# VectorE takes the last heads' sums before the down addition: a reordered queue in an attention and feed-forward kernel

## The chip, the cores and the metric

One core of one Trainium2 chip runs the kernel. The metric is the device time of one execution in microseconds (us), as the median of several runs. Four compute engines work side by side: TensorE (PE in the profile, its weight loads PEld), VectorE (DVE), ScalarE (ACT) and GpSimd (POOL). SyncE (SP) issues the DMA transfers. Each engine runs its own queue of instructions in order, and the queues meet only at semaphores.

## What is computed

64 batches of 128 tokens with 128 features go through one transformer layer: cross attention to 77 keys with 16 heads of 64, then a feed-forward part whose weights are rounded to -1, 0 or 1 and whose activations are rounded to 8 bits.

```python
def _act_quant(x):
    scale = 127.0 / jnp.clip(jnp.max(jnp.abs(x), axis=-1, keepdims=True), 1e-05)
    return jnp.clip(jnp.round(x * scale), -128.0, 127.0) / scale
def _bitlinear(x, w):
    return jnp.einsum('bsi,oi->bso', _act_quant(x), _weight_quant(w))
...
sim = jnp.einsum('bhid,bhjd->bhij', q, k) * SCALE
attn = jax.nn.softmax(sim, axis=-1)
out = jnp.einsum('bhij,bhjd->bhid', attn, v)
...
x = x + _L0_xattn_ref(_layernorm(x, axis=-1), ctx_768, Wq, Wk, Wv, Wo, bo)
h = _layernorm(x, axis=-1)
x = x + _bitlinear(jax.nn.silu(_bitlinear(h, w_gate)) * _bitlinear(h, w_up), w_down)
```

## The kernel before

Work is cut by batches. The four queues are written out by hand for a loop over steps `i` from 0 to 67. Step `i` makes the scores and the softmax of batch `i`, the attention output of batch `i - 1`, the second norm with gate and up of batch `i - 2`, the hidden rounding of batch `i - 3` and the down product of batch `i - 4`. Four batches form a group; `k = i % 4` is the place in the group. In each step up to 59 TensorE also makes four pieces of a table `g` (keys folded into the query weights) for the next group. ScalarE copies each piece out twice (`g_hi`, `g_full`), and GpSimd subtracts the copies into `g_lo` (L422, 128x308).

One step of one batch, as the steps of the prediction need it:

- TensorE makes the scores into three banks of `score_ps` (6, 6 and 4 heads; L1092, L1093, L1096). The banks also hold other things between two steps' scores: `y_ps` in bank 0, `x2t_ps` in bank 1, `down_ps` in bank 2, so the scores wait until these are read.
- VectorE takes maxima (L793), subtracts them (L800, `s_shifted`); ScalarE takes the exponential in two parts, heads 0 to 11 and 12 to 15 (L555, `exp_done`); VectorE sums both parts (`s_sum`, L804) and takes reciprocals (`s_reciprocal`, L809, `rcp_done`); GpSimd multiplies them in, again in two parts (L429). In GpSimd's queue this multiplication stands behind the fourth `g_lo` of the step.
- In the next step TensorE transposes the probabilities (L1050), ScalarE copies them (L518), and TensorE multiplies by the values (`project`, L1068). It then transposes `x2r`, the rounded input of the feed-forward part (L1106), and ScalarE copies that (L565) ahead of the second exponential.
- `add_y` (L822) and `add_down` (L833) on VectorE add the products of L1068 and L1118 to the running sums.
- The hidden part: ScalarE takes a tanh (`gate_tanh`, L587), VectorE makes the product (L715, L721) and its largest value (L726), and a step later rounds it (`h_round`, L742: 128x512 elements, SBUF to SBUF); ScalarE turns the rounded values into bf16 (`whole_h`, L581).

In the steps with `k` 1 and 2 VectorE also takes statistics of a later group's input (L659, L663) just ahead of `x2r` (L776).

Below, "tail n" is the end of VectorE's list in a step with `k = n`: first sums, `add_y`, first reciprocal and what follows them up to the end of the step. The next step begins with L746 (`x2_stats`) and L715 (`h_silu`).

Of the kernel before, what the change touches and what calls it, by code (L numbers as in the profile page):

```python
# [14 lines left out]
HEADS, HEAD_DIM = 16, 64  # L15
# [62 lines left out]
def runs(b):  # L78
    return 0 <= b < BATCHES
# [26 lines left out]
def build(nc, x_d, xt_d, ctx_d, wq_d, wk_d, wv_d, wo_d, bo_d, wf_d, vp_d, out_d):  # L106
    with ExitStack() as stack:
# [6 lines left out]
        def sem(name):  # L114
            return stack.enter_context(nc.semaphore(name))
# [132 lines left out]
        x2t_copied = sem("x2t_copied")  # L248
# [22 lines left out]
        y_added = sem("y_added")  # L271
        down_added = sem("down_added")
# [382 lines left out]
        def _(dve):  # L655
# [52 lines left out]
            def step(i, j, g, turn):  # L708
                k, p, q = j % GROUP, (j // GROUP) % 2, j % 2
                e, r = (j + 1) % 2, j % 2  # L710
                hidden, second, scores = runs(i - 3), runs(i - 2), runs(i)
# [26 lines left out]
                def h_round():  # L738
                    dve.wait_ge(hscale_done, i - 2)
                    if runs(i - 4):  # L740
                        dve.wait_ge(hw_done, i - 3)
                    dve.tensor_scalar(hr, hh, hscale[:, e:e + 1], ROUND, ALU.mult, ALU.add).then_inc(h_rounded, 1)  # L742
# [59 lines left out]
                def s_sum(n, h0, h1):  # L802
                    dve.wait_ge(exp_done, i * 2 + n + 1)
                    dve.tensor_reduce(out=rowsum[:, q, h0:h1], in_=prob[:, q, h0:h1, :], axis=AX.X,  # L804
                                      op=ALU.add).then_inc(sum_done, 1)

                def s_reciprocal(n, h0, h1):
                    dve.wait_ge(sum_done, i * 2 + n + 1)
                    dve.reciprocal(rowrcp[:, q, h0:h1], rowsum[:, q, h0:h1]).then_inc(rcp_done, 1)  # L809
# [15 lines left out]
                def add_down():  # L825
                    b = i - 4
                    if runs(b):
                        dve.wait_ge(down_ready, b + 1)
                        dve.wait_ge(ddeq_done, b + 1)
                        gb = b // GROUP  # L830
                        if b % GROUP == 0:
                            dve.wait_ge(out_free[gb % 2], (gb // 2 + 1) * 16)
                        dve.scalar_tensor_tensor(out_sb[:, gb % 2, b % GROUP, :], down_ps, ddeq[:, b % 2:b % 2 + 1],  # L833
                                                 x1[:, b % GROUP, :], ALU.mult, ALU.add).then_inc(down_added, 1)
# [78 lines left out]
                add_y()  # L913
                if scores:
                    s_reciprocal(0, 0, 12)
                add_down()
                if scores:
                    s_sum(1, 12, HEADS)
                if hidden:
                    h_round()  # L920
                if scores:
                    s_reciprocal(1, 12, HEADS)

            steps(step)

        @block.tensor
        def _(pe):
# [34 lines left out]
            def step(i, j, g, turn):  # L962
# [109 lines left out]
                def make_scores():  # L1072
                    if runs(i):
                        pe.wait_ge(xt_split, g + 1)
                        if i == 0:
                            pe.wait_ge(g0_split, HEADS)
                        if i >= 1:
                            pe.wait_ge(s_shifted, i * 2)
                        if runs(i - 2):
                            pe.wait_ge(y_added, i - 1)  # L1080
                        if runs(i - 3):
                            pe.wait_ge(x2t_copied, i - 2)
                        if runs(i - 5):
                            pe.wait_ge(down_added, i - 4)
                        at = 0
                        for c, heads in enumerate(S_HEADS):
                            cols = heads * KEYS
                            out = score_ps[:, c, 0:cols]
                            hi, lo = (t[:, p, k, at:at + cols] for t in (g_hi, g_lo))
                            if k == 0 and i >= GROUP:  # L1090
                                pe.wait_ge(g_copied, (g - 1) * HEADS + sum(S_HEADS[:c + 1]))
                            pe.matmul(out, xt_hi[:, p, k, :], hi, start=True, stop=False)  # L1092
                            pe.matmul(out, xt_lo[:, p, k, :], hi, start=False, stop=False)  # L1093
                            if k == 0 and i >= GROUP:
                                pe.wait_ge(g_split, (g - 1) * HEADS + sum(S_HEADS[:c + 1]))
                            last = pe.matmul(out, xt_hi[:, p, k, :], lo, start=False, stop=True)  # L1096
                            if c > 0:
                                last.then_inc(s_ready, 1)
                            at += cols
# [67 lines left out]
                if i < 2:  # L1167
                    make_scores()
# [5 lines left out]
                if i > 1:  # L1174
                    make_scores()
# [56 lines left out]
```

## Time and profile before

| what | value |
|---|---|
| runs | 684.49 us median of 3 (684.01 to 685.23) |
| profiled execution | 681.06 us, its span 679.5 us |
| TensorE matmuls busy | 636.8 us (94%) |
| VectorE busy | 609.7 us (90%) |
| ScalarE busy | 567.2 us (83%) |
| GpSimd busy | 495.4 us (73%) |

The span is the part of an execution between its first and last instruction that the profiler records; the 1.56 us between 679.5 and 681.06 lie around it. Busy is the time in which an engine has an instruction in work. A row of the timeline gives the start, the duration, the engine, the line, the operation with output and inputs, and in brackets how long the engine stood idle before it and who released it.

### The profile page before, as it was taken

How to read it: one execution, taken by the hardware profiler on the slowest of the kernel's cores; microseconds unless marked ns; L12 is line 12 of the kernel's file. 1: busy time of each engine (PE TensorE's matmuls, PEld its weight loads, DVE VectorE, ACT ScalarE, POOL GpSimd, SP SyncE). 2: the span in 40 equal slices, each digit the busy share in tenths (PEclk: the TensorE clock that was granted, in tenths of full speed). 3: DMA queues.
4: the chain of work that ended last, by engine and by line, in shares of the span. 5: the costliest groups of instructions: out<-in, count | busy, mean ns of one | idle time of the engine just before them, and what ended most of it. 6: DMA issues, size and time to landing. Idle time of an engine off the chain costs nothing.

```text
span 679.5 us, 15066 instructions
## 1 busy us (share of the span) xinstructions
PE 636.8 (94%) x4538; PEld 557.8 (82%) x4538; DVE 609.7 (90%) x1637; ACT 567.2 (83%) x1274; POOL 495.4 (73%) x778
## 2 busy tenths in 40 slices
PE   8799999999999999999999999999999999999763
PEld 7578889888888888888888888888888888887551
DVE  5948999999999999999999999999999999999995
ACT  5668889989888898989889898988989898887543
POOL 1557888797878878787977878787778878876340
PEclk9989999999999999999999999999999999999996
DMA  6455556455365645546564553656455464545210
GB/s 219 125 151 152 172 146 176 137 160 156 106 181 158 191 125 154 156 111 183 147 189 136 151 158 106 175 149 188 134 156 162 117 180 123 167 137 147 70 54 16
DMA packets 172303, 98.88 MB, mean 146 GB/s; under 512 B 5824, under 2 KB 165440, under 8 KB 172224
## 3 DMA queue, kind: packets, MB, share of 16 engines
q1 hardware_dynamic: 172224, 97.93, 50.5%
q8 instruction: 38, 0.62, 0.4%
q14 instruction: 41, 0.34, 0.2%
HBM read 53.34 MB, written 44.56 MB: 144 GB/s over the span
## 4 chain that ended last, share of the span: by engine, by line
PE 39%; ACT 17%; DVE 16%; POOL 14%; issue 11%; DMA 1%; SPq 0%; DVEq 0%; ACTq 0%
PE score_ps L1068 11%; POOL prob L429 10%; PE free_ps L1050 7%; POOL g_lo L422 4%; ACT prob L555 4%; ACT g_hi L502 3%; PE v_ps L1004 3%; ACT g_full L526 3%; PE v_ps L1006 2%; PE v_ps L1005 2%; ACT prob_t L518 2%; ACT vst L534 2%; DVE hbuf L721 2%; DVE hmax L726 2%; PE score_ps L1092 2%
## 5 line engine op out<-in xcount | busy, mean ns | idle before, releaser
L422 POOL TENSOR_TENSOR g_lo<-g_full,g_hi 128x308 fp32r<-128x308 f32 x240 | 196.3, 818 | 117.1 <-ACT g_full L526 117.1
L429 POOL TENSOR_TENSOR prob<-prob,rowrcp 128x924 f32<-128x924 f32 (+1 forms) x128 | 158.3, 1254 | 7.7 <-DVE rowrcp L809 7.7
L1068 PE MATMUL score_ps<-vp,prob_t 128*128 128x128 f32 (+1 forms) x1280 | 153.7, 275 | 4.2 <-DVE prob L800 4.2
L1068 PEld LDWEIGHTS score_ps<-vp,prob_t 128*128 128x128 f32 (+1 forms) x1280 | 147.9, 192 | 4.9 <-DVE prob L800 4.9
L518 ACT ACTIVATE prob_t<-free_ps 128x512 f32<-128x512 f32 (+1 forms) x192 | 95.8, 531 | 33.2 <-PE free_ps L1050 32.7
L804 DVE TENSOR_REDUCE rowsum<-prob 128x12 f32<-128x924 f32 (+1 forms) x128 | 100.7, 786 | 8.3 <-ACT prob L555 8.0
L793 DVE TENSOR_REDUCE rowmax<-score_ps 128x12 f32<-128x924 f32 (+1 forms) x128 | 101.0, 789 | 7.6 <-PE score_ps L1096 7.6
L555 ACT ACTIVATE prob<-prob,rstd 128x924 f32<-128x924 f32 (+1 forms) x128 | 103.1, 806 | 4.0 <-DVE prob L800 4.0
L1050 PE MATMUL free_ps<-ident,prob 128*128 128x128 f32 (+1 forms) x640 | 93.0, 275 | 12.9 <-POOL prob L429 12.7
L800 DVE TENSOR_TENSOR prob<-score_ps,rowmax 128x924 f32<-128x924 f32 (+1 forms) x128 | 101.0, 789 | 0.1
L534 ACT ACTIVATE vst<-v_ps 122x512 f32<-122x512 f32 (+1 forms) x158 | 95.3, 603 | 5.8 <-PE v_ps L1006 5.8
L1050 PEld LDWEIGHTS free_ps<-ident,prob 128*128 128x128 f32 (+1 forms) x640 | 68.9, 138 | 22.2 <-issue 13.9
L502 ACT ACTIVATE g_hi<-free_ps 128x308 fp32r<-128x308 f32 x120 | 50.8, 423 | 26.2 <-PE free_ps L938 26.1
L1004 PE MATMUL v_ps<-wp_hi,ctx_hi 96*122 96x512 f32 (+1 forms) x158 | 68.5, 433 | 3.6 <-ACT vst L534 3.6
L1092 PE MATMUL score_ps<-g_hi,xt_hi 128*128 128x462 f32 (+1 forms) x192 | 68.5, 357 | 0.7 <-DVE out_sb L833 0.7
L1093 PE MATMUL score_ps<-g_hi,xt_lo 128*128 128x462 f32 (+1 forms) x192 | 67.5, 352 | 0.0
L1096 PE MATMUL score_ps<-g_lo,xt_hi 128*128 128x462 f32 (+1 forms) x192 | 67.4, 351 | 0.0
L1006 PE MATMUL v_ps<-wp_hi,ctx_lo 96*122 96x512 f32 (+1 forms) x158 | 62.8, 398 | 0.0
L1005 PE MATMUL v_ps<-wp_lo,ctx_hi 96*122 96x512 f32 (+1 forms) x158 | 62.8, 397 | 0.0
L502 ACT ACTIVATE g_hi<-g_ps 128x308 fp32r<-128x308 f32 x124 | 53.2, 429 | 4.8 <-PE g_ps L938 4.8
L526 ACT ACTIVATE g_full<-g_ps 128x308 f32<-128x308 f32 x120 | 52.3, 436 | 0.0
L936 PE MATMUL g_ps<-ctx_hi,at_hi 96*128 96x308 f32 x124 | 49.0, 395 | 2.0 <-DVE g_lo L685 2.0
(119 smaller groups left out, 1534.5 us busy)
## 6 DMA issues: line engine op xcount, KB each, us to landing
vp<-vp_dram SPq DMA_DIRECT2D x64, 576.0 KB, 4.5
vp_dram<-vst SPq DMA_DIRECT2D x64, 308.0 KB
vp_dram<-vst SPq DMA_DIRECT2D x32, 256.0 KB
vp_dram<-vst SPq DMA_DIRECT2D x32, 180.0 KB
xt_in<-xt_dram SPq DMA_DIRECT2D x16, 256.0 KB, 4.4
x_in<-x_dram SPq DMA_DIRECT2D x16, 256.0 KB, 4.7
vp_dram<-vst SPq DMA_DIRECT2D x32, 128.0 KB
out_dram<-out_sb SPq DMA_DIRECT2D x16, 256.0 KB, 4.6
```

Source lines behind the costliest of these rows:

```text
L422: pool.tensor_tensor(lo, g_full[:, n % 2, :].rearrange("p (b k) -> p b k", b=GROUP), hi.bitcast(F32), ALU.subtract).then_inc(g_split, 1)
L429: pool.tensor_tensor(part, part, rowrcp[:, j % 2, h0:h1].unsqueeze(2) .broadcast_to([128, h1 - h0, KEYS]), ALU.mult).then_inc(p_ready, 1)
L502: act.activation(g_hi[:, p, :, h * KEYS:(h + 1) * KEYS], bank_[:, 0:GCOLS] .rearrange("p (b k) -> p b k", b=GROUP), ACT.Copy).then_inc(g_h ...
L518: act.activation(prob_t[:, c0:c1, :], PT_BANK[n][:, 0:(c1 - c0) * TOKENS] .rearrange("p (c t) -> p c t", t=TOKENS), ACT.Copy).then_inc(pt_ ...
L534: act.activation(vst[0:rows, n // 2, n % 2 * 512:(n % 2 + 1) * 512], SETUP[v_bank(tv * V_FILLS + f)][0:rows, :], ACT.Copy).then_inc(v_copi ...
L555: act.activation(part, part, ACT.Exp, scale=rstd1[:, p, k:k + 1]).then_inc(exp_done, 1)
L793: dve.tensor_reduce(out=mx, in_=ps, axis=AX.X, op=ALU.max).then_inc(max_done, 1)
L800: dve.tensor_tensor(pr, ps, mx_b, ALU.subtract).then_inc(s_shifted, 1)
L804: dve.tensor_reduce(out=rowsum[:, q, h0:h1], in_=prob[:, q, h0:h1, :], axis=AX.X, op=ALU.add).then_inc(sum_done, 1)
L1004: pe.matmul(out, hi, whi, start=True, stop=False)
L1050: last = pe.transpose(PT_BANK[n][0:P_ROWS[c], (c - c0) * TOKENS:(c - c0 + 1) * TOKENS], prob[:, 1 - q, :, :].rearrange("p h k -> p (h k)") ...
L1068: last = pe.matmul(y_ps, prob_t[0:P_ROWS[c], c, :], vp[0:P_ROWS[c], s, c, :], start=(c == 0), stop=(c == P_CHUNKS - 1))
```

## The change

In VectorE's list of a step, the second part of the sums and its reciprocal are moved up, ahead of the addition of the down product, and the rounding comes last. In the scores of TensorE, three waits that stood ahead of the first bank are each moved to the bank that they protect.

```diff
                 add_y()
                 if scores:
                     s_reciprocal(0, 0, 12)
-                add_down()
                 if scores:
                     s_sum(1, 12, HEADS)
+                if scores:
+                    s_reciprocal(1, 12, HEADS)
+                add_down()
                 if hidden:
                     h_round()
-                if scores:
-                    s_reciprocal(1, 12, HEADS)
...
-                        if runs(i - 2):
-                            pe.wait_ge(y_added, i - 1)
-                        if runs(i - 3):
-                            pe.wait_ge(x2t_copied, i - 2)
-                        if runs(i - 5):
-                            pe.wait_ge(down_added, i - 4)
                         at = 0
                         for c, heads in enumerate(S_HEADS):
                             cols = heads * KEYS
+
+                            if c == 0 and runs(i - 2):
+                                pe.wait_ge(y_added, i - 1)
+                            if c == 1 and runs(i - 3):
+                                pe.wait_ge(x2t_copied, i - 2)
+                            if c == 2 and runs(i - 5):
+                                pe.wait_ge(down_added, i - 4)
```

VectorE's queue before, the tail of one step in the middle of the kernel and the first rows of the next step:

```order
L809 RECIPROCAL rowrcp<-rowsum 128x12 [waits sum_done]
L833 SCALAR_TENSOR_TENSOR out_sb<-score_ps,ddeq,x 128x128 [waits ddeq_done,down_ready]
L804 TENSOR_REDUCE rowsum<-prob 128x4 [waits exp_done]
L742 TENSOR_SCALAR hbuf<-hbuf,hscale 128x512 [waits hw_done,hscale_done]
L809 RECIPROCAL rowrcp<-rowsum 128x4 [waits sum_done]
L746 BN_STATS bst<-x 128x6 [waits y_added]
L715 SCALAR_TENSOR_TENSOR hbuf<-hbuf,free_ps 128x512 [waits gate_tanh_done]
```

The same place of VectorE's queue in the changed kernel:

```order
L809 RECIPROCAL rowrcp<-rowsum 128x12 [waits sum_done]
L804 TENSOR_REDUCE rowsum<-prob 128x4 [waits exp_done]
L809 RECIPROCAL rowrcp<-rowsum 128x4 [waits sum_done]
L833 SCALAR_TENSOR_TENSOR out_sb<-score_ps,ddeq,x 128x128 [waits ddeq_done,down_ready]
L742 TENSOR_SCALAR hbuf<-hbuf,hscale 128x512 [waits hw_done,hscale_done]
L746 BN_STATS bst<-x 128x6 [waits y_added]
L715 SCALAR_TENSOR_TENSOR hbuf<-hbuf,free_ps 128x512 [waits gate_tanh_done]
```

The five instructions are the same; L833 has moved behind the two that concern the last four heads, the second L809 now stands directly behind the sum that it waits for, and L742 directly ahead of L746.

TensorE's queue in the changed kernel, the scores of the same step (one row per matmul; in the kernel before, the first row waits for all of x2t_copied, y_added, down_added, s_shifted and xt_split, and the fourth and seventh row for nothing):

```order
L1093 MATMUL score_ps<-g_hi,xt_hi 128x462 [waits y_added,s_shifted,xt_split]
L1094 MATMUL score_ps<-g_hi,xt_lo 128x462
L1097 MATMUL score_ps<-g_lo,xt_hi 128x462
L1093 MATMUL score_ps<-g_hi,xt_hi 128x462 [waits x2t_copied]
L1094 MATMUL score_ps<-g_hi,xt_lo 128x462
L1097 MATMUL score_ps<-g_lo,xt_hi 128x462
L1093 MATMUL score_ps<-g_hi,xt_hi 128x308 [waits down_added]
```

No matmul has moved; the wait for the down addition now stands ahead of the seventh matmul of nine.

## Rows read from the trace of the kernel before

**Rows 1.** One group: window, length, busy PE, PEld, DVE, ACT, POOL; clock, DMA share, GB/s.

```profile
310.16:349.46 39.30, 38.57 (x281) 34.15 (x280) 36.43 (x101) 35.12 (x81) 31.66 (x50) 1.00 0.54 154
```

**Rows 2.** Waits of the whole kernel: total us, times, longest us.

```profile
DVE out_sb L833 <- PE score_ps L1118: 28.7, 45, 2.7
...
PE score_ps L1092 <- DVE out_sb L833: 0.7, 4, 0.2
```

**Rows 3.** Timeline of VectorE, tail 2 of one group: start, duration, instruction.

```profile
331.63 0.22 DVE L809 RECIPROCAL rowrcp<-rowsum 128x12 f32<-128x12 f32 x1
331.76 0.28 DVE L833 SCALAR_TENSOR_TENSOR out_sb<-score_ps,ddeq,x 128x128 f32<-128x128 f32 x1
331.96 0.46 DVE L804 TENSOR_REDUCE rowsum<-prob 128x4 f32<-128x308 f32 x1
332.34 0.48 DVE L742 TENSOR_SCALAR hbuf<-hbuf,hscale 128x512 f32<-128x512 f32 x1
332.73 0.17 DVE L809 RECIPROCAL rowrcp<-rowsum 128x4 f32<-128x4 f32 x1
...
333.00 0.67 DVE L715 SCALAR_TENSOR_TENSOR hbuf<-hbuf,free_ps 128x512 f32<-128x512 f32 x1
```

**Rows 4.** Timeline of GpSimd behind tails 0, 1 and 2.

```profile
312.54 1.01 POOL L422 TENSOR_TENSOR g_lo<-g_full,g_hi 128x308 fp32r<-128x308 f32 x1 [1.68 <-ACT g_full L526]
...
322.09 0.79 POOL L422 TENSOR_TENSOR g_lo<-g_full,g_hi 128x308 fp32r<-128x308 f32 x1 [2.22 <-ACT g_full L526]
322.83 1.93 POOL L429 TENSOR_TENSOR prob<-prob,rowrcp 128x924 f32<-128x924 f32 x1
...
332.40 1.07 POOL L422 TENSOR_TENSOR g_lo<-g_full,g_hi 128x308 fp32r<-128x308 f32 x1 [1.35 <-ACT g_full L526]
```

**Rows 5.** Timeline of ScalarE: second exponential at tails 0 and 2, first at 348.35.

```profile
311.29 0.54 ACT L555 ACTIVATE prob<-prob,rstd 128x308 f32<-128x308 f32 x1
...
331.15 0.54 ACT L555 ACTIVATE prob<-prob,rstd 128x308 f32<-128x308 f32 x1
...
348.35 1.08 ACT L555 ACTIVATE prob<-prob,rstd 128x924 f32<-128x924 f32 x1
```

**Rows 6.** Timeline of VectorE, tail 0 of the same group.

```profile
312.43 0.48 DVE L742 TENSOR_SCALAR hbuf<-hbuf,hscale 128x512 f32<-128x512 f32 x1
...
313.09 0.68 DVE L715 SCALAR_TENSOR_TENSOR hbuf<-hbuf,free_ps 128x512 f32<-128x512 f32 x1
```

**Rows 7.** Timeline of VectorE around tail 1, from x2r to x2r.

```profile
319.63 0.32 DVE L776 TENSOR_SCALAR x2r<-score_ps,xscale 128x128 f32<-128x128 f32 x1
...
322.70 0.48 DVE L742 TENSOR_SCALAR hbuf<-hbuf,hscale 128x512 f32<-128x512 f32 x1
...
323.63 0.69 DVE L715 SCALAR_TENSOR_TENSOR hbuf<-hbuf,free_ps 128x512 f32<-128x512 f32 x1 [0.18 <-ACT hbuf L587]
...
330.17 0.32 DVE L776 TENSOR_SCALAR x2r<-score_ps,xscale 128x128 f32<-128x128 f32 x1
```

**Rows 8.** Timeline of TensorE: two transposes of x2r, and one of the probabilities.

```profile
320.35 0.27 PE L1106 MATMUL score_ps<-ident,x2r 128*128 128x128 f32 x1
...
330.64 0.30 PE L1106 MATMUL score_ps<-ident,x2r 128*128 128x128 f32 x1 [0.24 <-DVE x2r L776]
...
335.96 0.52 PE L1050 MATMUL free_ps<-ident,prob 128*128 128x128 f32 x3 [0.26 <-POOL prob L429]
```

**Rows 9.** Timeline of VectorE: the first sums that open tail 3 and the next tail 0.

```profile
339.60 1.12 DVE L804 TENSOR_REDUCE rowsum<-prob 128x12 f32<-128x924 f32 x1 [0.38 <-ACT prob L555]
...
349.46 1.12 DVE L804 TENSOR_REDUCE rowsum<-prob 128x12 f32<-128x924 f32 x1
```

**Rows 10.** Timeline of VectorE, then GpSimd, in step 60, which has no g_lo.

```profile
626.20 1.60 DVE L742 TENSOR_SCALAR hbuf<-hbuf,hscale 128x512 f32<-128x512 f32 x1
...
625.78 1.73 POOL L429 TENSOR_TENSOR prob<-prob,rowrcp 128x924 f32<-128x924 f32 x1 [1.48 <-DVE rowrcp L809]
627.96 0.70 POOL L429 TENSOR_TENSOR prob<-prob,rowrcp 128x308 f32<-128x308 f32 x1 [0.45 <-DVE rowrcp L809]
```

## The prediction, made before the run

> **What bounds the kernel now.** I read the busy time of one group of four steps first, then the list of waits, then the timelines of the four engines side by side over that group. The group takes 39.30 us, and TensorE is busy for 38.57 of them at the full clock (1.00, that is 2.4 GHz) [rows 1]. So TensorE's order of work sets the pace, and no reordering elsewhere can give more than its 0.73 us idle per group, some 10 us over 14 groups. The largest wait that the change touches is VectorE's wait for the down product: 28.7 us in 45 places [rows 2]. It looks like a prize, but VectorE waits there for an engine that is itself full.
>
> TensorE's idle time has two causes that matter here. Behind the step with `k = 2` the transpose of `x2r` waits 0.24 us for VectorE, and behind tails 0 and 2 the transposes of the probabilities wait for GpSimd (0.26 us in the second case) [rows 8]. GpSimd is late there by a short chain: transpose of `x2r`, ScalarE's copy and second exponential, `g_full`, `g_lo`, the two products with the reciprocals.
>
> The rows show one thing more, which decides the case. The rounding L742 and GpSimd's operations hold each other up. L742 takes 0.48 us, but in step 60 it takes 1.60: it begins at 626.20 while GpSimd's product runs from 625.78 to 627.51, and ends 0.29 us after it, at 627.80 [rows 10]. At tail 1 it is issued at 322.70 and ends at 323.18, 0.30 after `g_lo`'s end at 322.88 [rows 4, 7]. The other way round, at tails 0 and 2 L742 begins 0.11 and 0.06 us ahead of `g_lo`, keeps its 0.48, and `g_lo` takes 1.01 and 1.07 in place of 0.79 [rows 3, 4, 6]. So the one that is first goes on, and the other stands. The Trainium skill, page "SBUF — State Buffer", section "Who interferes with whom", states this as an exclusive lock on a port pair that GpSimd shares with VectorE's two-port modes, taken by whoever issues first, with the loser fully blocked; the trace agrees, with the 1.60 us. By that rule any lead decides, a tenth of a microsecond too, which would give the sum below.
>
> **The new tail, from tail 2, where nothing waits** [rows 3]. Starts now: first reciprocal 331.63, down addition +0.13, second sums +0.20, rounding +0.38, second reciprocal +0.39, L715 +0.27 (with L746 between). In the new order the second sums start 0.13 after the first reciprocal, at 331.76, if their exponential is done; it ends at 331.69 [rows 5]. The second reciprocal needs their result, so it can't overlap them as the rounding did: not before 331.76 + 0.46 = 332.22. Then the down addition +0.13 = 332.35 and the rounding +0.20 = 332.55. That is 0.21 later than now, and the order towards `g_lo` (332.40) turns round: the rounding comes 0.15 us behind it instead of 0.06 ahead. At tail 0 the exponential ends at 311.83 [rows 5], so the sums start at 311.86 and by the same steps the rounding at 312.65, 0.11 behind `g_lo`'s 312.54. This is no accident of one step: rounding and `g_lo` both follow from the end of the same exponential, by about 0.82 and 0.71 us.
>
> I take it that `g_lo` then wins. It runs its 0.79, and the rounding ends 0.30 behind it. **Tail 0:** 312.54 + 0.79 + 0.30 = 313.63; the next instruction may start 0.09 before that end (332.82 against 332.73) and L715 0.18 later (0.27 less the 0.09 of the reciprocal that is gone, an estimate from the same rows): 313.72 against 313.09 [rows 6], 0.63 us late. **Tail 2:** 333.19 + 0.30 + 0.09 = 333.58 against 333.00, 0.58 late.
>
> Where does this lateness go? VectorE has no idle time from L715 to `x2r` in any step, so it arrives there whole. After tail 0, `x2r` ends at 319.95 now, and its transpose starts at 320.35 [rows 7, 8]. The other transpose shows that 0.15 us must lie between them (330.49 to 330.64). So there is 0.25 us of slack, and 0.63 - 0.25 = **0.38 us** arrive on TensorE, once per group, in front of the product chain that sets the pace. After tail 2 no statistics are taken, and the first sums of tail 3 wait 0.38 us for the exponential [rows 9]. Of 0.58, 0.20 is left, which ends in tail 3's own wait for the down product: nothing.
>
> **Tail 1.** L715 waits 0.18 us for the tanh [rows 7], which ScalarE reaches by a full queue. The rounding, issued 0.38 earlier without the sums between, now stands behind `g_lo` until the same 323.18. The wait removed gives nothing. **Tail 3.** What VectorE gains (under 0.1 us, since the rounding is behind `g_lo` here too) ends at the next first sums, which start at 349.46, 0.03 behind the exponential's end at 349.43 [rows 5, 9]. That exponential stands behind copies of TensorE's transposes. Nothing again.
>
> **What GpSimd gets back.** Where `g_lo` goes first it isn't stretched (0.22 and 0.28 saved), but then the rounding steps in between it and the product, which at tail 1 takes 1.93 in place of 1.73 [rows 4, 10]: 0.20 lost. Net 0.02 at tail 0, hidden by the late `x2r`, and 0.08 at tail 2, which TensorE does wait for: -0.08 per group. By GpSimd's spans this is thin, and the Trainium skill ("Perfetto Trace Analysis", "GPSIMD Instruction") calls such spans unreliable and wants start-to-start spacing; at tail 1 that is 0.74 between `g_lo` and product, near the span's 0.79, so the reading stands.
>
> **The last four steps with scores (60 to 63).** VectorE never idles there. The rounding is stuck behind the first product in both orders and ends at 627.80; the reciprocal behind it is gone, so about 0.09 us per step are gained, 0.4 in all. It supposes that the rounding slips in between GpSimd's two products, as it does between `g_lo` and product at tail 1; if it doesn't, each step loses 0.70 less 0.09 instead [rows 10], 2.4 in all, which I keep for the range.
>
> **The split of the waits.** The scores wait 0.7 us in all for the down addition [rows 2], so there is nothing to gain. But the down addition now ends at about 332.35 + 0.28 = 332.63, so with the old place of the wait the first bank would be held up after tails 0 and 2. The third bank comes six matmuls after the first, so the split hides this. I cost it at 0, with a third of a microsecond for each of two tails per group if it weren't there.
>
> **Sum.** The tail 0 pattern with statistics behind it occurs 13 times (steps 4 to 52), tail 2's 14 times: 13 x 0.38 - 14 x 0.08 - 0.4 = 4.9 - 1.1 - 0.4 = +3.4 us. The profiled execution of 681.06 would take 684.5; the runs shown have a median 3.4 us above it, so I forecast 684.49 + 3.4 = 687.9 us, slower by 0.5%. A measurement of this kernel tells about 0.2%, 1.4 us.
>
> **Rivals.**
> - *The rounding still wins both races.* The leads of 0.11 and 0.15 are small, and the rows show outcomes only for leads of -0.06 and +0.42 of GpSimd. Then VectorE loses only 0.21 or so, inside its slack, but `g_lo` is held up by the rounding's later start, 0.22 at tail 0 and 0.21 at tail 2, and TensorE waits for that chain in both: 13.5 x 0.43 - 0.4 = +5.4, 689.9 us.
> - *Split outcome*: the rounding wins at tail 0, where its lag is smaller, and loses at tail 2: 13.5 x (0.22 - 0.08) - 0.4 = +1.5, 686.0 us.
> - *Faster.* The lateness doesn't reach TensorE after tail 0. The place is the transpose of `x2r` in the step with `k = 1`; the point is 0.25 us of slack. If the blocked rounding held VectorE up by less than that (the queue behind it going on beneath it, say), only GpSimd's savings were left: 13.5 x -0.10 - 0.4 = -1.8, 682.7 us. Against it: in step 60 nothing went on beneath.
> - *No change.* The waits freed in tails 1 and 3 find some use that I don't see and repay the loss: 684.5 us. For it speaks that all four queues are near full and small shifts are given back often.
>
> **Chances.** Forecast 0.50, both races won by the rounding 0.12, split 0.13, faster 0.12, no change 0.13. Slower: the first two and most of the split, 0.70; same 0.17; faster 0.13. The range of 8 in 10 goes from 683.0, between the faster case and none, to 691.0, which takes in the bad case with the last steps' loss. Given slower, 685.9 to 691.0.
>
> **What would show it.** L742 of about 0.9 to 1.0 us behind tails 0 and 2, `g_lo` of 0.79 everywhere, and L581 on ScalarE now waiting for L742 there. The transpose of `x2r` waiting some 0.3 us for VectorE behind tail 0. The down product's wait nearly gone in tail 1 and 3, and L715's wait for the tanh longer. The group at about 39.6 us. Wrong would be: L742 of 0.48 with `g_lo` of 1.0 (the first rival), or a transpose of `x2r` that doesn't wait.

## The result: slower by 0.6%, and the profile after

The changed kernel takes 688.54 us (median of 4 runs, 688.19 to 690.03) against 684.68 us of the kernel before (4 runs, 684.01 to 685.23). The ratio is 1.0061 (95% interval 1.0043 to 1.0078), some 4 us slower. The forecast was 687.9, slower by 0.5%.

The profiled execution of the changed kernel is the slowest of its four, 690.03 us with a span of 688.4, so its span can't be compared with 679.5 as a whole. By the starts of the first sums in steps 4 and 60, steps 4 to 60 took 550.06 us before and 553.85 after: +3.79. The last three steps up to step 63 took 29.57 and 29.38: -0.19. The rest of the 8.9 us lies at both ends: 2.6 us ahead of step 4 and 2.7 behind step 63. Part of it is TensorE's clock. Here are two stretches of 2 us of the changed kernel, columns as in [rows 1]:

```profile
50.00:52.00 2.00, 2.00 (x7) 1.78 (x6) 0.21 (x1) 0.27 (x1) 1.48 (x3) 0.50 0.99 284
666.00:668.00 2.00, 2.00 (x13) 1.93 (x12) 1.41 (x7) 1.35 (x3) 0.57 (x3) 0.50 0.00 0
```

The granted clock is 0.50 there (1.2 GHz). In the kernel before it is 1.00 from 50 to 52 us, and also from 660 to 662, in the same step as the second stretch. It doesn't belong to the change. The kernel with VectorE's old order and the waits split, one of the experiments below, has the half clock at both places in its profiled execution:

```profile
50.00:52.00 2.00, 2.00 (x7) 1.73 (x6) 0.00 (x0) 0.61 (x2) 1.23 (x3) 0.50 0.45 111
660.00:662.00 2.00, 2.00 (x11) 1.77 (x12) 1.93 (x6) 0.64 (x2) 0.92 (x3) 0.50 0.00 0
```

Two kernels with the new order have 1.00 at one of them (the rounding to every second element from 50 to 52 us, the rounding off the port from 660 to 662). It differs from one execution to the next in either order, and the profiled execution of the kernel before, at 681.06 us, is shorter than any of its other executions on record. The median moved by 3.9 us, which the steps in between explain without it.

One group, the one that [rows 1] shows for the kernel before (steps 28 to 32), now takes 39.63 us; TensorE's busy time has hardly changed (38.78 against 38.57), VectorE's has risen from 36.43 to 38.36:

```profile
314.85:354.48 39.63, 38.78 (x281) 34.18 (x280) 38.36 (x101) 34.95 (x81) 31.56 (x50) 1.00 0.53 151
```

VectorE in tail 0 of that group, to be read against [rows 6]; the second exponential (ScalarE's L555) starts at 316.00 and lasts 0.54:

```profile
316.58 0.47 DVE L804 TENSOR_REDUCE rowsum<-prob 128x4 f32<-128x308 f32 x1 [0.28 <-ACT prob L555]
317.09 0.18 DVE L809 RECIPROCAL rowrcp<-rowsum 128x4 f32<-128x4 f32 x1
317.19 0.35 DVE L833 SCALAR_TENSOR_TENSOR out_sb<-score_ps,ddeq,x 128x128 f32<-128x128 f32 x1
317.46 0.87 DVE L742 TENSOR_SCALAR hbuf<-hbuf,hscale 128x512 f32<-128x512 f32 x1
...
318.46 0.67 DVE L715 SCALAR_TENSOR_TENSOR hbuf<-hbuf,free_ps 128x512 f32<-128x512 f32 x1
```

GpSimd at the same place, against the first row of [rows 4]:

```profile
317.26 0.79 POOL L422 TENSOR_TENSOR g_lo<-g_full,g_hi 128x308 fp32r<-128x308 f32 x1 [1.67 <-ACT g_full L526]
318.01 1.92 POOL L429 TENSOR_TENSOR prob<-prob,rowrcp 128x924 f32<-128x924 f32 x1
```

The order of the two has turned round. `g_lo` starts 0.20 ahead of L742 and takes its own 0.79; L742 takes 0.87 in place of 0.48 and ends at 318.33, 0.28 behind `g_lo`'s end. From the end of the exponential to L715 it was 1.26 us (311.83 to 313.09), now it is 1.92 (316.54 to 318.46). VectorE does not show as idle in this: **the stall stands inside the duration of L742**. What it does downstream is seen on TensorE. The transposes of `x2r` in the steps with k = 1 and k = 2, against [rows 8], where only the second one waited:

```profile
325.45 0.30 PE L1107 MATMUL score_ps<-ident,x2r 128*128 128x128 f32 x1 [0.26 <-DVE x2r L776]
...
335.76 0.30 PE L1107 MATMUL score_ps<-ident,x2r 128*128 128x128 f32 x1 [0.26 <-DVE x2r L776]
```

By the starts of these transposes the loss can be placed. From the step with k = 0 to the one with k = 1 it was 9.54 us (310.81 to 320.35) and is 9.93 (315.52 to 325.45):

```profile
310.81 0.27 PE L1106 MATMUL score_ps<-ident,x2r 128*128 128x128 f32 x1
...
315.52 0.27 PE L1107 MATMUL score_ps<-ident,x2r 128*128 128x128 f32 x1
```

From the list of waits after:

```profile
ACT hw L581 <- DVE hbuf L742: 24.3, 33, 1.5
PE score_ps L1107 <- DVE x2r L776: 10.0, 27, 2.6
DVE hbuf L715 <- ACT hbuf L587: 5.8, 18, 0.8
PE free_ps L1050 <- POOL prob L429: 5.8, 29, 0.8
DVE out_sb L833 <- PE score_ps L1119: 3.8, 3, 2.7
```

and the same waits before:

```profile
PE free_ps L1050 <- POOL prob L429: 12.7, 33, 2.9
ACT hw L581 <- DVE hbuf L742: 7.3, 5, 1.5
PE score_ps L1106 <- DVE x2r L776: 6.3, 14, 2.6
DVE hbuf L715 <- ACT hbuf L587: 5.0, 18, 0.8
```

VectorE's wait for the down product fell from 28.7 us [rows 2] to 3.8. That is 25 us of waiting removed from the second busiest engine, and the kernel became slower: the busy time that took its place (1.93 us per group) holds the stalls and no more work. The x2r wait is the one that grew in front of TensorE: 13 more times, 3.7 us more. ScalarE's wait for the rounding grew by 17 us, but from step 8 to 56 the rows show TensorE waiting only for `x2r` (0.54 us per group, 0.28 before) and for GpSimd's product (0.35, 0.49 before), so no part of it arrives there.

### The profile page after: what moved, and what is told of

Same layout as the page of the kernel before. It is cut to its first block, busy times and chain, and to the rows that moved or that the text cites. A ratio compares the mean times of both kernels' runs of the same rounds, so it can differ in the third digit from the quotient of the medians.

```text
span 688.4 us, 15035 instructions
## 1 busy us (share of the span) xinstructions
PE 642.7 (93%) x4538; PEld 562.6 (82%) x4538; DVE 636.6 (92%) x1637; ACT 564.8 (82%) x1274; POOL 494.9 (72%) x778
## 4 chain that ended last, share of the span: by engine, by line
PE 36%; DVE 25%; issue 16%; ACT 13%; POOL 8%; DMA 1%; DVEq 0%; SPq 0%; ACTq 0%
PE score_ps L1068 9%; POOL prob L429 6%; PE free_ps L1050 5%; ACT prob L555 4%; DVE hbuf L721 3%; DVE hmax L726 3%; DVE hbuf L742 2%; PE v_ps L1004 2%; DVE prob L800 2%; PE v_ps L1005 2%; PE v_ps L1006 2%; DVE rowmax L793 2%; POOL g_lo L422 2%; ACT g_hi L502 2%; PE score_ps L1107 2%
## 5 line engine op out<-in xcount | busy, mean ns | idle before, releaser
L422 POOL TENSOR_TENSOR g_lo<-g_full,g_hi 128x308 fp32r<-128x308 f32 x240 | 189.6, 790 | 124.0 <-ACT g_full L526 123.9
L429 POOL TENSOR_TENSOR prob<-prob,rowrcp 128x924 f32<-128x924 f32 (+1 forms) x128 | 164.0, 1300 | 5.9 <-DVE rowrcp L809 5.9
L555 ACT ACTIVATE prob<-prob,rstd 128x924 f32<-128x924 f32 (+1 forms) x128 | 102.9, 804 | 4.1 <-DVE prob L800 4.1
L581 ACT ACTIVATE hw<-hbuf 128x512 bf16<-128x512 f32 x64 | 40.7, 636 | 25.9 <-DVE hbuf L742 24.3
L742 DVE TENSOR_SCALAR hbuf<-hbuf,hscale 128x512 f32<-128x512 f32 x64 | 55.8, 871 | 0.0
```

The costliest lines, as they stand in the source:

```text
L422: pool.tensor_tensor(lo, g_full[:, n % 2, :].rearrange("p (b k) -> p b k", b=GROUP), hi.bitcast(F32), ALU.subtract).then_inc(g_split, 1)
L429: pool.tensor_tensor(part, part, rowrcp[:, j % 2, h0:h1].unsqueeze(2) .broadcast_to([128, h1 - h0, KEYS]), ALU.mult).then_inc(p_ready, 1)
L555: act.activation(part, part, ACT.Exp, scale=rstd1[:, p, k:k + 1]).then_inc(exp_done, 1)
```

## The experiments

Theory: the new order lets GpSimd's `g_lo` begin ahead of the rounding, the two can't run at the same time, and VectorE's lateness reaches TensorE behind tail 0 alone, through `x2r`. Main rival: it is the new order itself (the reciprocal that waits for its own sum, the late down addition) that costs, equally in every tail. "Group" is the mean of the twelve groups from step 8 to step 56, by the starts of the first sums. The kernel before was run again beside the others, and each ratio is to those runs.

| kernel | median us | ratio to the kernel before (95%) | group us |
|---|---|---|---|
| before | 684.37 to 684.88 | | 39.33 |
| changed | 688.54 | 1.0061 (1.0043 to 1.0078) | 39.61 |
| new order with k = 0 only | 689.18 | 1.0078 (1.0059 to 1.0096) | 39.70 |
| new order with k = 1, 2, 3 | 682.75 | 0.9975 (0.9965 to 0.9986) | 39.21 |
| rounding ahead of the down addition | 684.48 | 1.0004 (0.9991 to 1.0017) | 39.32 |
| rounding to every second element | 688.20 | 1.0061 (1.0047 to 1.0076) | 39.61 |
| changed, statistics late | 713.27 | 1.0420 (1.0399 to 1.0442) | 41.56 |
| before, statistics late | 679.36 | 0.9929 (0.9912 to 0.9946) | 38.96 |
| new order, waits not split | 691.59 | 1.0106 (1.0088 to 1.0124) | 39.82 |
| split alone | 683.99 | 0.9993 (0.9979 to 1.0007) | 39.29 |
| changed, rounding off the port | 681.61 | 0.9960 (0.9945 to 0.9974) | 39.35 |
| before, rounding off the port | 677.98 | 0.9909 (0.9891 to 0.9926) | 39.11 |
| changed, statistics late, off the port | 676.27 | 0.9890 (0.9868 to 0.9912) | 39.00 |
| rounding in GpSimd's gap | 669.70 | 0.9793 (0.9776 to 0.9811) | 38.56 |

**Which tail costs.** Each of the first two kernels keeps the split of the waits and chooses the order by step:

```diff
+                if k == 0:
+                    if scores:
+                        s_sum(1, 12, HEADS)
+                    if scores:
+                        s_reciprocal(1, 12, HEADS)
+                    add_down()
+                    if hidden:
+                        h_round()
+                else:
+                    add_down()
+                    if scores:
+                        s_sum(1, 12, HEADS)
+                    if hidden:
+                        h_round()
+                    if scores:
+                        s_reciprocal(1, 12, HEADS)
```

The second kernel has `k != 0` in the first line.

> The new order of VectorE only in steps with k = 0, the old order in the others; waits split as in the changed kernel. The port theory (the rounding falls behind g_lo and VectorE's lateness reaches TensorE only behind tail 0, where statistics follow) expects the whole loss here: 13 x 0.38 = +4.9 us against the kernel before, 0.1 less for step 60, so a ratio of about 1.007, no less than the changed kernel, with the x2r transpose in steps k = 1 waiting some 0.25 us for VectorE. The rival that each reordered tail costs the same on VectorE (the reciprocal that now stalls behind its own sum, some 0.1 us each) expects a quarter of the changed kernel's loss: +1 us, ratio 1.0015.

> The new order only in steps with k = 1, 2 and 3, the old one with k = 0. The port theory expects a small gain: 14 x 0.08 for GpSimd's unstretched g_lo behind tail 2 and 0.3 in the last steps, -1.4 us against the kernel before, ratio 0.998, though L742 takes some 0.86 us in three tails of four. The rival of an equal cost per tail expects three quarters of the loss: +3 us, ratio 1.004.

The reordering of one tail in four costs 0.78%, no less than the whole change. The reordering of the other three gains 0.25%. The two together, +0.53%, are near the changed kernel's +0.61%. The rival of an equal cost per tail is out by both signs.

**Is it the order of L742 and `g_lo`?** The next kernel swaps two neighbours of the changed kernel:

```diff
+                if hidden:
+                    h_round()
                 add_down()
-                if hidden:
-                    h_round()
```

> The changed kernel with one swap: the rounding (L742) ahead of the down addition (L833), so that it is issued some 0.2 us earlier. Sums and reciprocal still stand directly behind each other, the down addition is later than ever. The port theory expects L742 to begin about 0.08 us ahead of g_lo behind tails 0 and 2, to keep its 0.48 us there, and g_lo to be stretched to about 1.0: VectorE is then only 0.2 us late, inside its slack, and the time is that of the kernel before within 0.2%, ratio 1.000. The rival that the stalled reciprocal or the late down addition is what costs expects the loss to stay: ratio 1.005 to 1.006. If a lead of 0.08 is not enough for the rounding, the first theory expects the changed kernel's time too, but then L742 stays at 0.86 us.

The time is that of the kernel before. VectorE, then GpSimd, in tail 0 of a group in this kernel:

```profile
313.64 0.18 DVE L809 RECIPROCAL rowrcp<-rowsum 128x4 f32<-128x4 f32 x1
313.73 0.48 DVE L742 TENSOR_SCALAR hbuf<-hbuf,hscale 128x512 f32<-128x512 f32 x1
314.12 0.35 DVE L833 SCALAR_TENSOR_TENSOR out_sb<-score_ps,ddeq,x 128x128 f32<-128x128 f32 x1
...
313.81 1.05 POOL L422 TENSOR_TENSOR g_lo<-g_full,g_hi 128x308 fp32r<-128x308 f32 x1 [1.58 <-ACT g_full L526]
```

L742 starts 0.08 us ahead of `g_lo` and keeps its 0.48; `g_lo` is stretched instead. The reciprocal is as stalled as in the changed kernel and the down addition later still, and alone they cost nothing. They do make VectorE late: behind tail 0, L715 starts 1.49 us after the end of the second exponential, against 1.26 before and 1.91 in the changed kernel (medians of the twelve groups). So 0.23 us of the changed kernel's lateness come from the order and 0.42 from the blocked rounding. The 0.23 disappear in the 0.25 us of slack that lie ahead of the transpose of `x2r`; together they don't fit.

**Can the port be taken out?** First, in the changed kernel, with the output spread over a wider buffer:

```diff
-        th, gs, hh, hr = (hbuf[:, n, :] for n in range(4))
+        th, gs, hh = (hbuf[:, n, :] for n in range(3))
+        hr_wide = sb("hr_wide", [128, HIDDEN, 2])
+        hr = hr_wide[:, :, 0]
```

> The changed kernel with the rounding's output written to every second element of a wider buffer (ScalarE reads it from there), same values. VectorE is 0.1 to 0.15 us earlier behind tail 0, and GpSimd's chain 0.2 us shorter in front of TensorE: about -0.35 us per group and -0.4 in each of the last four steps, some 6 us less than the changed kernel, ratio to the kernel before about 0.997. The rival that L742 is long for a reason of its own (its place, or the data) expects it longer still or as long as 0.86 and a time of 1.006 or more.

This missed: the time didn't change, and the rounding took what it took before, 0.87 us behind `g_lo` and 0.48 in the last three steps, where no product of GpSimd runs. The rounding here, tail 0 of a group:

```profile
314.97 0.87 DVE L744 TENSOR_SCALAR hr_wide<-hbuf,hscale 128x512 f32<-128x512 f32 x1
```

So spacing the output doesn't change the form in which it runs, and the run says nothing for or against the port. The next two kernels use another form:

```diff
-                    dve.tensor_scalar(hr, hh, hscale[:, e:e + 1], ROUND, ALU.mult, ALU.add).then_inc(h_rounded, 1)
+                    dve.tensor_scalar(hr, hh, hscale[:, e:e + 1], ROUND, ALU.mult, ALU.add,
+                                      accum_out=hsum[:, e:e + 1]).then_inc(h_rounded, 1)
```

This form doesn't give the rounded hidden values, so these kernels leave the rounding out of what they compute; VectorE also gets a short instruction that writes out the sum (0.08 us), and everything else is as it was.

> The changed kernel with the rounding in another form of the same instruction, which also writes out a sum of its row (to a column that nothing reads). The form written to every second element had kept its 0.87 us, so it still shared the port. The Trainium skill, page SBUF - State Buffer, section Who interferes with whom, names this form as one that stays out of the two-port modes; no run here has shown it yet. If it does, L742 takes some 0.7 to 0.8 us in every tail and in the last four steps, g_lo stays at 0.79 us and the product behind it falls from 1.93 to 1.73. The port theory then expects about -0.3 us per group and -0.4 in each of the last steps: some 5 us less than the changed kernel, ratio to the kernel before 0.997 to 0.999. If the port is not what holds L742 up, the time is the changed kernel's or more, 1.006.

> The kernel before with the rounding in the form that also writes out a sum (as in the run beside it). The port theory expects g_lo at 0.79 us behind tails 0 and 2 in place of 1.01 and 1.07, the product at 1.73 behind tails 1 and 3, and L742 at 0.7 to 0.8 us everywhere, in the last four steps too (1.60 before). VectorE is 0.2 to 0.3 us later per tail, inside the slack behind tail 0. TensorE's waits for GpSimd, 0.22 and 0.26 us per group, go: -0.35 us per group and -0.8 in each of the last four steps, some 8 us, ratio 0.988. If the port costs nothing in this order, the slower rounding makes it 1.000 or more.

The rounding and GpSimd in a tail of the changed kernel with this form:

```profile
354.47 0.74 DVE L743 TENSOR_SCALAR_CACHE_REDUCE hbuf<-hbuf,hscale 128x512 f32<-128x512 f32 x1
...
354.26 0.80 POOL L423 TENSOR_TENSOR g_lo<-g_full,g_hi 128x308 fp32r<-128x308 f32 x1 [1.81 <-ACT g_full L527]
355.02 1.74 POOL L430 TENSOR_TENSOR prob<-prob,rowrcp 128x924 f32<-128x924 f32 x1
```

Its lag behind `g_lo` is the same as ever (0.21 us), but it takes 0.74 us, its mean over all 64 is 0.736, `g_lo` takes 0.80 and the product 1.74. Nothing holds anything up. An instruction that by itself is half again as long makes both kernels faster, the changed one by 1.0% and the one before by 0.9%. Of the latter, a part comes from the last steps: from step 60 to 63 it takes 27.01 us against 29.57. The size was near for the kernel before (0.991 for 0.988) and a little better than expected for the changed one (0.996 for 0.997 to 0.999). The Trainium skill, "SBUF — State Buffer", "Who interferes with whom", excepts just this form from those that take the shared ports; the 0.74 and 0.80 agree.

The two kernels also show what the port does not explain. With the rounding off the port in both, the new order is still the slower one, by 3.6 us (681.61 against 677.98; per group 39.35 against 39.11), and at the same place. The transpose of `x2r` in the step with k = 1, in the changed kernel and then in the one before:

```profile
362.34 0.30 PE L1109 MATMUL score_ps<-ident,x2r 128*128 128x128 f32 x1 [0.32 <-DVE x2r L778]
...
360.04 0.30 PE L1108 MATMUL score_ps<-ident,x2r 128*128 128x128 f32 x1
```

In the old order the longer rounding puts L715 at 1.53 us behind the exponential's end, 0.27 later than in the kernel before, which uses up the slack without a wait. The new order puts it at 1.79, and these 0.26 us arrive whole. So it isn't the blocked rounding as such that costs, but VectorE's lateness beyond 0.25 us, whatever it is made of.

**Does the lateness go through `x2r` alone?** The statistics that stand ahead of `x2r` in two steps are moved behind it, in the changed kernel and in the kernel before:

```diff
-                if k in (1, 2) and next_group(i) and next_group(i + GROUP):
-                    stats_pair(g + 2, p, turn + 2, 2 * k - 2)
                 if second:
                     x2_round()
+                if k in (1, 2) and next_group(i) and next_group(i + GROUP):
+                    stats_pair(g + 2, p, turn + 2, 2 * k - 2)
```

> The kernel before with the statistics behind x2r. Only the transpose of x2r in steps k = 2 waits for VectorE there, 0.24 us per group: 14 x 0.24 = -3.4 us, ratio 0.995. If it comes out equal to the changed kernel with the same edit, the reordering costs nothing once x2r is early. If x2r is not what TensorE waits for, 1.000.

> The changed kernel with the statistics of steps k = 1 and 2 taken behind x2r (L776) instead of ahead of it, so that x2r comes some 0.7 us earlier there. If the loss reaches TensorE through the transpose of x2r alone, that transpose waits no more in either step (0.26 us each per group): the group falls from 39.60 to about 39.1 us and the time by some 7 us, ratio to the kernel before about 0.995 to 0.997. If the lateness reaches TensorE on another way too (scores, hidden part, exponential), the loss stays in part: ratio 1.002 or more.

The kernel before gains 0.7%, more than the 0.5% expected. The wait for `x2r` is gone, and behind tail 2 `g_lo` now begins half a microsecond ahead of the rounding and isn't stretched (0.78 us for 1.07). The changed kernel loses 4.2%, the largest miss of the study. VectorE, then GpSimd, in tail 1 of a group:

```profile
338.20 2.02 DVE L742 TENSOR_SCALAR hbuf<-hbuf,hscale 128x512 f32<-128x512 f32 x1
340.14 0.28 DVE L746 BATCH_NORM_STATS2 bst<-x 128x6 f32<-128x128 f32 x1
...
337.46 0.78 POOL L422 TENSOR_TENSOR g_lo<-g_full,g_hi 128x308 fp32r<-128x308 f32 x1 [2.13 <-ACT g_full L526]
338.21 1.73 POOL L429 TENSOR_TENSOR prob<-prob,rowrcp 128x924 f32<-128x924 f32 x1
```

With `x2r` early, the exponential and `g_lo` come early too, but VectorE, which has the statistics still to do, reaches the rounding later against them. L742 is issued at 338.20, when `g_lo` has 0.04 us to go; it does not get in between, the product goes first, and L742 ends at 340.22, 0.28 behind the product's end at 339.94. Tail 2 is like it: there the rounding is issued 0.08 us behind the product's start and takes 1.94. These two tails in four lose 1.1 us each. That is the same mechanism at a higher price, by the rows; that it is the whole of it is what the next run shows.

> The changed kernel with the statistics behind x2r, and the rounding in the form that stays off the port (its hidden values are not the rounded ones). The same edit of the statistics made the changed kernel with the common rounding 4.2% slower: L742 was issued 0.08 us after GpSimd's long product had begun and took 1.94 to 2.02 us in two tails of four. If that is the whole of it, L742 takes 0.74 us here in every tail and the late statistics give what they give the kernel before (-0.4 us per group), so the time is some 5 us below the 681.6 of the same kernel with early statistics: 676 to 678 us, ratio 0.988 to 0.990. If the late statistics do harm in this order by another way, a ratio above 1.00 stays.

From 713.27 to 676.27 us, with the rounding's form alone. The late statistics are worth 0.35 us per group here (39.35 to 39.00), as in the kernel before (39.33 to 38.96).

So the pair that was to answer the question of this part doesn't answer it, since moving the statistics brought on another loss. The profiles of the two kernels that the question is about do. Over steps 4 to 56 of the changed kernel, the way from the transpose of `x2r` in k = 0 to that in k = 1 grew by 5.20 us in thirteen groups. The other three ways, over steps 5 to 60, changed by +0.27 (k = 1 to 2), -1.06 (k = 2 to 3) and -0.53 (k = 3 to 0) in fourteen. So the loss lies ahead of the transpose with k = 1, and the rest of the group gives 1.3 us back.

**The split of the waits.**

> VectorE's new order alone: the three waits of the scores are back ahead of the first bank. The down addition ends behind tails 0 and 2 some 0.4 us after TensorE has reached the scores, so the first bank waits 0.5 us there. Behind tail 0 most of it falls into waits that TensorE has later anyway (0.16 for GpSimd, 0.26 for x2r), behind tail 2 some 0.3 is left: +0.4 us per group, 5 to 6 us more than the changed kernel, ratio 1.014. If the split is worth nothing, 1.006 as the changed kernel.

> The split of the waits alone, VectorE's order as before. The scores wait 0.7 us in all for the down addition in the kernel before, none of it in front of work that is needed, so every theory that puts the loss on VectorE's order expects the kernel before's time, ratio 1.000. Were a wait between the banks to cost TensorE anything by itself (192 banks), the ratio would be above 1.002.

The split alone is worth nothing (0.9993, interval across 1). With the new order it is worth 3 us, half of what was expected: the list of waits of the kernel without it has this row,

```profile
PE score_ps L1092 <- DVE out_sb L833: 13.3, 32, 0.9
```

13.3 us of waits, of which 3 us reach the time. In the twelve groups, the first bank waits 0.39 us behind tail 0 and 0.35 behind tail 2. Behind tail 0 it takes the place of two waits that the changed kernel has there, 0.16 us for GpSimd and 0.26 for `x2r`, and costs nothing. Behind tail 2 it takes the place of 0.19 us for GpSimd, and some 0.2 us per group remain.

**A version that beats both.** VectorE's order, with the waits split and the statistics late:

```diff
                     s_reciprocal(0, 0, 12)
+                if hidden:
+                    h_round()
                 if scores:
                     s_sum(1, 12, HEADS)
-                if scores:
-                    s_reciprocal(1, 12, HEADS)
                 add_down()
-                if hidden:
-                    h_round()
+                if scores:
+                    s_reciprocal(1, 12, HEADS)
```

> A version meant to beat both: the rounding in its common form directly behind the first reciprocal, where GpSimd stands idle for over a microsecond ahead of its fourth g_lo, then the last four heads' sums, the down addition and the second reciprocal; waits split; statistics behind x2r. The port theory expects L742 at 0.48 us, g_lo at 0.79 and the product at 1.73 in every tail, because nothing of GpSimd's is in flight while L742 runs, and L742 at 0.48 in the last four steps too, where it is issued 0.16 us ahead of the product (1.60 in the kernel before, 1.1 us each). With TensorE's idle time of 0.73 us per group nearly used up: 38.7 us per group, -8 to -9 us, and -4 us in the last steps: 671 to 674 us, ratio 0.980 to 0.985. If the place of the rounding doesn't matter, it is the 679.4 us of the kernel before with late statistics, ratio 0.993.

669.70 us, ratio 0.9793. VectorE, then GpSimd, in a tail 0, and the whole group:

```profile
307.94 0.22 DVE L809 RECIPROCAL rowrcp<-rowsum 128x12 f32<-128x12 f32 x1
308.08 0.41 DVE L742 TENSOR_SCALAR hbuf<-hbuf,hscale 128x512 f32<-128x512 f32 x1
...
309.09 0.79 POOL L422 TENSOR_TENSOR g_lo<-g_full,g_hi 128x308 fp32r<-128x308 f32 x1 [1.85 <-ACT g_full L526]
309.85 1.73 POOL L429 TENSOR_TENSOR prob<-prob,rowrcp 128x924 f32<-128x924 f32 x1
```

```profile
306.71:345.27 38.56, 38.56 (x281) 34.09 (x280) 36.38 (x100) 34.94 (x81) 30.99 (x50) 1.00 0.53 152
```

L742 is over 0.60 us before `g_lo` begins, and TensorE is busy for all of the 38.56 us. The time is 1.3 us below the range that was expected. One part of the expectation missed: in tail 2 the two begin at the same time, and `g_lo` is stretched there.

```profile
289.67 0.41 DVE L742 TENSOR_SCALAR hbuf<-hbuf,hscale 128x512 f32<-128x512 f32 x1
...
289.67 1.07 POOL L422 TENSOR_TENSOR g_lo<-g_full,g_hi 128x308 fp32r<-128x308 f32 x1 [1.06 <-ACT g_full L526]
```

TensorE doesn't wait for it any more. The last steps gained 3.4 us in three (26.19 us from step 60 to 63, 29.57 before): L742, issued at 616.03, 0.17 ahead of the product, takes 0.42 there in place of 1.60.

## Why the prediction was right, and where it wasn't

- **The race.** The forecast had `g_lo` ahead by 0.11 us behind tail 0 and 0.15 behind tail 2. It was 0.20 and 0.18, since the new neighbours follow each other more slowly than the old ones: the reciprocal starts 0.04 us behind the end of its sum, and the rounding 0.27 us behind the down addition's start (0.20 was taken from [rows 3], where a sum followed). GpSimd won, as forecast; the swap of two lines showed that with a lead of 0.08 the rounding wins.
- **VectorE's lateness behind tail 0.** Forecast 0.63 us, measured 0.66 (1.92 against 1.26). Behind tail 2 it was forecast at 0.58 and is 0.60 by the same count.
- **On TensorE.** Forecast 0.38 us per group between the transposes of `x2r` with k = 0 and k = 1, measured 0.39 in the group shown and 5.20 us over thirteen groups, where 4.9 were forecast; a transpose that didn't wait now waits 0.26, and the two runs by step put the loss at tail 0. Of the lateness, 0.21 us were forecast as the order's own, small enough for the slack if the rounding isn't blocked. The swap of two lines showed 0.23 and no loss.
- **Tails 1 and 3 give nothing.** The wait for the down product went and the group didn't get shorter; L715's wait for the tanh rose from 0.18 to 0.27 in tail 1. The run with the new order in k = 1, 2 and 3 bounds all they and tail 2 give together: 0.12 us per group (39.33 to 39.21), where 0.08 was forecast.
- **The sum.** 4.9 - 1.1 = 3.8 us for steps 4 to 60, measured 3.79. For the last steps -0.1 us per step, measured -0.06; the rounding does slip in between GpSimd's two products there (it takes 1.17 and 1.27 us and ends 0.29 behind the first). By the transposes the terms were +5.20 and -1.06, and the two that were put at nothing came to +0.27 and -0.53. That these remainders cancel, and that the sum fits to a hundredth, is luck.
- **The split** was the step that was mis-sized: a third of a microsecond for each of two tails per group, some 9 us if it weren't there. It is worth 3 us. It was priced as if every wait fell on the path, while 13.3 us of waits cost 3 us of time; behind tail 0 the wait only takes the place of those for GpSimd and `x2r`, and behind tail 2 that of the 0.19 us for GpSimd. It didn't enter the sum, since the split is part of the change.
- **The rival "faster"**, for which the queue behind a blocked rounding would have to go on, is out: L746 began only 0.08 us ahead of L742's end, at 2.02 us as at 0.87.
- **Left open:** what the new order costs with the common rounding once `x2r` is early. The run made for it brought on the 2.02 us roundings, and there is none with the late statistics and the old order off the port.

## What to carry to other kernels

Ask of every instruction that is moved not only what waits for it but what it will run beside. Two engines without a semaphore between them can still hold each other up, a shift of 0.3 us can turn the order round, and the price is the rest of the other engine's instruction. Whether it reaches the time depends on the slack further on: here 0.23 us of lateness were free and 0.65 were not. An instruction whose duration differs between places in the same kernel (here 0.48 and 1.60 us before anything was changed) is the sign to look for; it doesn't show as idle time.

## What the runs showed of the hardware

- VectorE's rounding (128x512, f32, SBUF to SBUF) and GpSimd's operations exclude each other. Blocked, the rounding ends 0.27 to 0.30 us behind GpSimd's instruction, whatever its length (0.79 or 1.73). Blocking, it stretches `g_lo` by 0.21 to 0.29.
- In the race for `g_lo`, with VectorE 0.05 to 0.12 us ahead, or level to a hundredth, VectorE went first; with 0.17 or more behind, GpSimd. Nothing was seen in between.
- Between two of GpSimd's instructions in a row the waiting rounding gets in if it has been issued 0.18 us or more before the first one ends, and didn't when it was issued 0.04 before. Then it waits for the second as well: 2.02 us for an instruction of 0.4 to 0.5.
- The form of the rounding that also writes out its sum runs beside GpSimd: 0.74 us, with `g_lo` at 0.80 and the product at 1.74.
- A wait between the banks of the scores costs TensorE nothing that can be measured (0.9993, interval 0.9979 to 1.0007).
